# Graph layer and mixture of experts on one core: 37 early columns for 33, unrolled edge loops, and normalised rows stored from a ring of four

**Profile.** How to read it: one execution, slowest core, us unless ns; L and a number is a source line. 1 busy time by engine, 2 the same in 40 slices (tenths; PEclk the granted TensorE clock), 3 DMA queues, 4 the chain that set the end, 5 groups by cost and what they waited for, 6 DMA issues and landing times. The chain is left out here.

```text
span 1082.5 us, 18606 instructions
## 1 busy us (share of the span) xinstructions
PE 727.8 (67%) x4067; PEld 485.1 (45%) x4068; DVE 690.0 (64%) x1624; ACT 488.1 (45%) x1030; POOL 642.9 (59%) x587
## 2 busy tenths in 40 slices
PE   3943443444444445576665497179999999999995
PEld 2622222222222222333333375147777777777773
DVE  3775876777778767666666477935555555555553
ACT  2534434543554345444544143235554545454552
POOL 7757777777777777777777441224443443344342
PEclk9965555555555555555555598579999999999998
DMA  8876787777877887766676384922222222222210
GB/s 245 269 262 221 240 295 283 238 267 263 290 258 233 293 286 238 248 222 225 219 234 211 114 278 148 357 70 39 36 37 41 37 42 44 40 40 44 39 15 1
DMA packets 80121, 188.41 MB, mean 174 GB/s; under 512 B 14275, under 2 KB 44954, under 8 KB 77782
## 3 DMA queue, kind: packets, MB, share of 16 engines
q1 hardware_dynamic: 45764, 114.00, 29.8%
q0 software_dynamic: 32272, 71.54, 25.3%
q10 hardware_dynamic: 2050, 2.49, 0.8%
HBM read 105.30 MB, written 84.57 MB: 175 GB/s over the span
## 5 line engine op out<-in xcount | busy, mean ns | idle before, releaser
L627 POOL DMA_INDIRECT arena<-h_rows,arena x383 | 419.1, 1094 | 124.2 <-issue 81.4
L1030 DVE SCALAR_TENSOR_TENSOR arena<-arena 128x256 f32<-128x256 f32 x416 | 199.4, 479 | 156.6 <-ACT arena L770 147.4
L770 ACT ACTIVATE arena<-arena 128x256 f32<-128x256 f32 x416 | 192.3, 500 | 205.2 <-DMA arena<-h_rows,arena 203.1
L1449 POOL DMA_INDIRECT xs<-ffn_in,q_tok x56 | 58.5, 1044 | 189.6 <-ACT xs L1532 188.4
L1626 PE MATMUL ps<-arena,xs 128*128 x1344 | 156.2, 273 | 2.3 <-DVE xs L1564 2.3
L1602 PE MATMUL ps<-arena,xs 128*128 x672 | 156.7, 384 | 0.9 <-DVE xs L1545 0.9
L1626 PEld LDWEIGHTS ps<-arena,xs 128*128 128x128 f16 x1344 | 130.3, 98 | 31.9 <-issue 7.6
L1564 DVE SCALAR_TENSOR_TENSOR xs<-ps,sh,xs 128x512 f16<-128x512 f32 x112 | 78.9, 746 | 86.9 <-ACT xs L1525 86.9
L1516 ACT ACTIVATE xs<-xs 128x512 f32<-128x512 f32 x112 | 70.6, 630 | 102.7 <-DVE xs L1555 101.2
L1456 POOL DMA_INDIRECT out_dram<-xs,q_tok x56 | 88.6, 1583 | 33.0 <-ACT xs L1532 17.0
L1290 PE MATMUL ps<-ident,arena 128*128 128x128 f32 x66 | 22.7, 448 | 114.9 <-DVE arena L1016 114.9
(11 more groups left out here) (260 smaller groups left out, 1086.5 us busy)
## 6 DMA issues: line engine op xcount, KB each, us to landing
running_max<-arena SPq DMA_DIRECT2D x104, 512.0 KB
arena<-in_L_ffn_W_dram SPq DMA_DIRECT2D x16, 1024.0 KB, 6.5
w_parts<-arena SPq DMA_DIRECT2D x8, 1024.0 KB
arena<-h_rows,arena POOLq DMA_INDIRECT x383, 3.6
arena<-w_parts SPq DMA_DIRECT2D x5, 1024.0 KB, 7.1
arena<-in_L_ffn_b_dram SPq DMA_DIRECT2D x1, 4096.0 KB, 14.7
early_columns<-arena SPq DMA_DIRECT2D x4, 896.0 KB, 4.6
ffn_in<-arena SPq DMA_DIRECT2D x1, 3300.0 KB, 11.8
```

The lines of the kernel that those rows point to most:

```text
L627: pool.indirect_dma_start(gath[:, s, :], None, h_dram, bass.IndirectOffsetOnAxis(index, 0), bounds_check=last_h, oob_is_err=False)\
L770: act.activation(run[:, k, s, :], gath[:, s, :], ACT.Copy, scale=col(w_e, g * G + s)).then_inc(s_scaled, 1)
L1030: dve.scalar_tensor_tensor(out=run[:, k, s, :], in0=before, scalar=col(flag, g * G + s), in1=run[:, k, s, :], op0=ALU.add, op1=ALU.max).th ...
```

**Old kernel.**

| what | us |
|---|---|
| median of 3 runs (lowest, highest) | 1084.57 (1082.95, 1085.04) |
| the profiled execution, its span | 1084.26, 1082.5 |
| row gathers of the edge stage on GpSimd, busy; idle before them, of that issue | 419.1; 124.2, 81.4 |
| first add of a node tile; last normalisation | 618.02; 668.82 |
| GpSimd's subtraction for the distances, start and busy time of the two | 684.19, 7.76 |
| ScalarE's root of one column in the node stage, mean | 0.294 |
| start and busy time of the clear of the token buffers; start of the first token gather | 704.09, 0.98; 705.33 |
| DMA share and rate, 617 to 640 us | 0.81, 261 GB/s |
| DMA share and rate, 680 to 700 us | 1.07, 398 GB/s |
| granted TensorE clock, 60 to 617 us; 640 to 660 us | 0.50 to 0.51; 1.00 |

**Computes.**

```python
x = x + gnn(layernorm(x), edge_weight, src, dst, ...)
x = x + ffn(layernorm(x), Wg, bg, W1, b1, W2, b2)

def gnn(feat, weight, src, dst, W_pool, b_pool, W_self, b_self, W_neigh, b_neigh):
    h = relu(feat @ W_pool.T + b_pool)
    neigh = segment_max(h[src] * weight, dst, num_segments=3125)      # 0 where a node has no edge
    return feat @ W_self.T + b_self + (neigh @ W_neigh.T + b_neigh)

def ffn(xf, Wg, bg, W1, b1, W2, b2):                                  # 8 experts, hidden size 1024
    top_w, top_i = top_k(xf @ Wg + bg, 2)
    w_dense = sum(one_hot(top_i, 8) * softmax(top_w)[..., None], axis=1)
    out = zeros_like(xf)
    for e in range(8):
        h = gelu(xf @ W1[e] + b1[e])
        out = out + w_dense[:, e:e + 1] * (h @ W2[e] + b2[e])
    return out
```

**Change tried.** The second column of a group comes early from group 14 on instead of group 18 on: 37 early columns, and 379 gathers of h rows. The group loops of SyncE, ScalarE, VectorE and TensorE are unrolled; those of GpSimd stay loops. In the node stage the normalised rows go into a ring of four and are stored tile by tile; five of the eight rows of b1 are loaded between them and three behind, instead of all after the routing; VectorE adds tile n, inverts n-1, takes statistics of n, normalises n-1 and joins the statistics of n; ScalarE's and TensorE's work on the normalised rows comes one tile later. The routing weights are stored by themselves. ScalarE makes the distances of the second one-hots, tile by tile, in place of a subtraction on GpSimd. The token buffers are moved to a place of their own and cleared before the routing ends.

```diff
@@ -64,7 +64,7 @@
 FEW, MANY = len(FEW_SLOTS), len(MANY_SLOTS)
-FIRST_MANY = 2 * (NEXP + 1)
+FIRST_MANY = 14
 PRE_COLS = tuple(g * G + s for g in range(1, GROUPS)
...
@@ -83,9 +83,16 @@
-def pre_at(group, few):
-    return group - 1 if few else (FIRST_MANY - 1) * FEW + (group - FIRST_MANY) * MANY
+def pre_slots(group):
+    if not 1 <= group < GROUPS:
+        return ()
+    return FEW_SLOTS if group < FIRST_MANY else MANY_SLOTS
+def pre_at(group):
+    return sum(len(pre_slots(g)) for g in range(1, group))
...
@@ -415,11 +421,12 @@
         oh_row = xs_flat[:, 0:ROWS].bitcast(F16).rearrange("p (c t j) -> p c t j", c=2, t=NT)
-        distance = xs_flat[:, ROWS + NT * MOE_TILES:ROWS + NT * MOE_TILES + ROWS // 2].bitcast(F16)\
-            .rearrange("p (t j) -> p t j", t=NT)
+        TG_AT = ROWS + NT * MOE_TILES + 8
+        tg = xs_flat[:, TG_AT:TG_AT + RING * XW].rearrange("p (u d) -> p u d", d=XW)
         oh_col = xs_flat[:, ROWS:ROWS + NT * MOE_TILES].bitcast(F16).rearrange("p (c t j) -> p c t j", c=2, t=NT)
         W2_EVERY = 4
-        W_LOADS = EARLY + 3
+        W_LOADS = EARLY + 2 + NEXP
+        B1_DURING = tuple(range(5, NT, 4))
         TG, TR, TT, TQ = 2, 3, 1, 0
...
@@ -428,10 +435,10 @@
-            for it in turns(eng, NEXP):
+            for it in range(NEXP):
                 body(it, BOTH)
             body(NEXP, REST)
-            with eng.Fori(NEXP + 1, GROUPS // 2 - 1) as it:
+            for it in range(NEXP + 1, GROUPS // 2 - 1):
                 body(it, NONE)
...
@@ -524,17 +524,19 @@
                 load_early(0, FEW)
-                for it in turns(sp, LAST):
-                    body(it, BOTH)
-                body(LAST, BOTH)
-                body(NEXP, REST)
-                with sp.Fori(NEXP + 1, GROUPS // 2 - 1) as it:
-                    body(it, NONE)
-                body(GROUPS // 2 - 1, END)
+                groups(sp, body)
                 for k in range(2):
+                def keep_x2(n):
+                    sp.wait_ge(s_x2, n + 1)
+                    sp.dma_start(tile_of(x2_v, n)[:, 0:D], x2_ring[:, n % XR, :]).then_inc(s_x2s[n % XR], 16)
+                def load_b1(e):
+                    sp.dma_start(b1_s[:, e, :], b1[e:e + 1, :].rearrange("e h -> (e h)").partition_broadcast(P))\
+                      .then_inc(s_w, 16)
+                sp.wait_ge(s_js, 16)
                 for n in range(NT):
...
@@ -548,14 +550,21 @@
                           .then_inc(s_w, 16)
+                    if n in B1_DURING:
+                        load_b1(B1_DURING.index(n))
+                    if n:
+                        keep_x2(n - 1)
+                keep_x2(NT - 1)
+                for e in range(len(B1_DURING), NEXP):
+                    load_b1(e)
                 sp.wait_ge(s_wd, 1)
-                sp.dma_start(x2_v, x2_all).then_inc(s_x2s, 16)
+                sp.dma_start(x2_v[:, :, D:XW], cand).then_inc(s_wds, 16)
                 sp.wait_ge(s_hf, 1)
+                sp.wait_ge(s_wds, 16)
                 sp.dma_start(w2_p[:, EARLY:NEXP - LATE], w2_split[EARLY:NEXP - LATE].rearrange("e p k -> p e k"))\
                   .then_inc(s_w, 16)
-                sp.wait_ge(s_x2s, 16)
-                sp.dma_start(b1_s.rearrange("p e h -> p (e h)"),
-                             b1.rearrange("e h -> (e h)").partition_broadcast(P)).then_inc(s_w, 16)
+                for r in range(XR):
+                    sp.wait_ge(s_x2s[r], 16 * len(range(r, NT, XR)))
                 sp.wait_ge(s_x1s, 16 * NT)
...
@@ -660,13 +669,8 @@
                           allow_small_or_imprecise_dtypes=True).then_inc(s_z, 1)
-                pool.wait_ge(s_z, 1)
                 pool.wait_ge(s_x1s, 16 * NT)
-                pool.wait_ge(s_hf, 1)
-                for a, b in HALVES:
-                    each = [P, b - a, P]
-                    pool.tensor_tensor(distance[:, a:b, :], half_h[:, 0, 1, a:b].unsqueeze(2).to_broadcast(each),
-                                       iota_h[:, :].unsqueeze(1).to_broadcast(each), ALU.subtract).then_inc(s_ds, 1)
+                pool.memset(tg[:, :, :], 0.0).then_inc(s_tok0, 1)
...
@@ -799,20 +802,25 @@
                 evac_n(0)
-                for n in range(NT + 1):
-                    if n:
+                for n in range(NT + 2):
+                    if 1 <= n <= NT:
                         deviation(n - 1)
                         evac_n(n + 1)
-                    if n:
-                        evac_x2(n - 1)
+                    if n >= 2:
+                        evac_x2(n - 2)
                 act.wait_ge(s_dif, 1)
                 act.activation(th, th, ACT.Tanh, scale=0.5).then_inc(s_th, 1)
+                act.wait_ge(s_z, 1)
+                act.wait_ge(s_x1s, 16 * NT)
+                act.wait_ge(s_hf, 1)
                 for h, (a, b) in enumerate(HALVES):
-                    act.wait_ge(s_ds, h + 1)
-                    act.activation(distance[:, a:b, :], distance[:, a:b, :], ACT.Abs).then_inc(s_da, 1)
+                    for n in range(a, b):
+                        last = act.activation(oh_row[:, 1, n, :], iota_h[:, :], ACT.Abs, scale=-1.0,
+                                              bias=low_second[:, n:n + 1])
+                    last.then_inc(s_da, 1)
                     act.wait_ge(s_da, h + 1)
-                    act.activation(oh_row[:, 1, a:b, :], distance[:, a:b, :], ACT.Relu, scale=-1.0,
+                    act.activation(oh_row[:, 1, a:b, :], oh_row[:, 1, a:b, :], ACT.Relu, scale=-1.0,
                                    bias=ones[:, 0:1]).then_inc(s_or, 1)
...
@@ -1105,22 +1113,34 @@
                     dve.wait_ge(s_rstd2, n + 1)
-                    dve.tensor_scalar(x2_all[:, n, 0:D], xs[:, n, 0:D], mean_var2[:, n, 0:1], rstd2[:, n:n + 1],
+                    if n >= XR:
+                        dve.wait_ge(s_x2p, n - XR + 1)
+                        dve.wait_ge(s_x2s[n % XR], 16 * (n // XR))
+                    dve.tensor_scalar(x2_ring[:, n % XR, :], xs[:, n, 0:D], mean_var2[:, n, 0:1], rstd2[:, n:n + 1],
                                       ALU.subtract, ALU.mult).then_inc(s_x2, 1)
                     dve.tensor_tensor(xs[:, n, 0:D], xs[:, n, 0:D], ps[:, 4 + n % 2, 0:D], ALU.add).then_inc(s_x1, 1)
+                def statistics2(n):
                     dve.wait_ge(s_x1, n + 1)
                     dve.bn_stats(st2[:, n, :], xs[:, n, 0:D]).then_inc(s_nst, 1)
+                def join2(n):
                     dve.wait_ge(s_nst, n + 1)
                 for n in range(NT + 1):
+                    if n < NT:
+                        add(n)
                     if n:
                         invert(n - 1)
+                    if n < NT:
+                        statistics2(n)
+                    if n:
                         norm(n - 1)
                     if n < NT:
-                        add(n)
+                        join2(n)
                 link = linker(dve, s=s_r, count=qr)
...
@@ -1157,7 +1177,7 @@
                 link(dve.tensor_tensor(prod, oh, w12.unsqueeze(3).to_broadcast([P, 2, NT, NEXP]), ALU.mult))
-                dve.tensor_tensor(x2_all[:, :, D:XW], prod[:, 0], prod[:, 1], ALU.add).then_inc(s_wd, 1)
+                dve.tensor_tensor(cand, prod[:, 0], prod[:, 1], ALU.add).then_inc(s_wd, 1)
                 dve.wait_ge(s_wd, 1)
...
@@ -1182,6 +1202,7 @@
                 link(dve.tensor_scalar(half_i[:, 1], slot_i, 7, None, ALU.arith_shift_right))
+                dve.tensor_copy(low_second, half_i[:, 0, 1])
                 dve.tensor_copy(half_h, half_i).then_inc(s_hf, 1)
...
@@ -1379,15 +1400,15 @@
                 turn(0)
-                for n in range(NT + 2):
+                for n in range(NT + 3):
                     if n + 1 < NT:
                         product(n)
-                    if 1 <= n <= NT:
-                        turn2(n - 1)
-                    if n >= 2:
-                        gate(n - 2)
+                    if 2 <= n < NT + 2:
+                        turn2(n - 2)
+                    if n >= 3:
+                        gate(n - 3)
                 pe.wait_ge(s_mem, 1)
...
@@ -1442,7 +1462,6 @@
                 last_tok = pool.to_reg(N - 1)
-                pool.memset(tg[:, :, :], 0.0).then_inc(s_tok0, 1)
                 pool.wait_ge(s_tok0, 1)
```

More of the change, by code:

```diff
@@ L73 @@
 PRE_STORES = ((8, 0, 7), (14, 7, 14), (20, 14, 21), (24, 21, 28), (NT, 28, NPRE))
-HR = 4
+HR, XR = 4, 4
 X_CHUNKS = ((0, 5), (5, 10), (10, 15), (15, 20), (20, NT))
@@ L178, in gnn_moe @@
         at[0] = B1_AT
-        x2_all = carve([NT, XW])
-        at[0] = B1_AT
         vrow = carve([D])
@@ L194, in gnn_moe @@
         x2T = carve([2, KD, P])
+        x2_ring = carve([XR, D])
         st2 = carve([NT, 6])
@@ L215, in gnn_moe @@
         half_h = carve([2, 2, NT], F16)
+        low_second = carve([NT])
         code_h = carve([NT + 1], F16)
@@ L398, in gnn_moe @@
         s_x2 = sem("x2_ready")
-        s_x2p, s_x2T, s_x2s = sem("x2_transposed"), sem("x2T_ready"), sem("x2_stored")
```

(32 more changed lines are left out.)

**Predicted.** Three serial stretches were touched: edge stage paced by GpSimd's gathers, node stage by TensorE and DMA, routing by VectorE's comparisons. -5.6 + 2 - 5 - 1.3 = -9.9, so 1074.7 us; range 1066 to 1082.

**Effect.** The edit saved 1.6% of the run time.

The kernel after takes 1068.3 us (median of 4 runs, 1063.31 to 1069.5) beside 1084.8 us of the kernel before in the same session (median of 4, 1082.95 to 1085.04): 16.5 us less. The ratio, taken over all the runs and not from the medians, is 0.9843 (95% interval 0.981 to 0.9876), so 1.6% faster. The profiled execution took 1069.5 us, its span 1067.8 us; the two profiled spans differ by 14.7 us.

What follows compares the result with a forecast made beforehand.

Steps and rivals of the forecast that it cites:

- four gathers go, at 1.40 us each, so 5.6 us less: Edge stage: GpSimd's row gathers set the pace, one every 1.40 us, so four fewer save 5.6 us.
- The input gathers cost nothing: Before the edge stage: four added input gathers, 1.3 us each, fit inside GpSimd's 7.76 us wait for stored rows.
- The node stage: 2 us more, net: Node stage: at most 4 us gained by VectorE's new order, against added stores and bias loads; net 2 us more.
- TensorE was taken as a floor: Node stage: TensorE, busy 18.76 us of 20, leaves at most 0.15 us a tile, 4 us, to gain.
- DMA engines full: Node stage: moved stores and bias loads raise the DMA share from 0.78 to 1.09, so normalisation waits at times.
- its way to a slower kernel: Node stage: stores queue behind weight and bias loads, some 15 us net more, 1087 us; slower given 0.06.
- The routing stretch: 5 us less by the distances, 1.3 by the clear: Routing: ScalarE's distances replace GpSimd's subtraction beside VectorE's comparisons, 5 us less; buffer clear leaves the token gather's path, 1.3 less.
- The expert stage is unchanged: Expert stage, after the first token gather: no change in time.

**Why the time fell by more than was forecast.**

The forecast was 1074.7 us, 9.9 less than before, range 1066 to 1082; 1068.3 us lies in the range, 6.4 us below the forecast, and the gain was 16.5 us by the medians. The direction was right, and one term of the sum, the edge stage, was mis-sized: 5.6 us forecast, 12.1 measured.

**The main cause of the gain is the edge stage.** It gives 12.1 of the 14.7 us between the two profiled spans: 5.2 us because four row gathers are gone, and 6.8 because those left were held up less by VectorE. The routing stretch gives 6.1, and the node stage takes 2.5 back.

**The failed step: "four gathers go, at 1.40 us each, so 5.6 us less".** This took the pace of the 379 gathers that stay for unchanged. The pace of 1.40 us is no constant of a gather. It is 1.00 us for the gather, 0.30 us between two, and a stretch that only some have. Four gathers are worth 5.2 us by that, and two kernels with loops, alike but for 33 or 37 early columns, differ by 5.1 us at equal stretch. The other 6.8 us of the edge stage came from the stretch, which fell from 36.1 us in the profile of before to 29.3 after. Most of it falls on the 56 or 57 gathers that overlap one of VectorE's 64 low-part operations of the weight split: 25.0 us before and 18.2 after, 0.44 and 0.32 us each, while the other gathers have 0.03 us each in both. One end of a group in the kernel before (timeline; start, length, engine):

```profile
261.65 2.33 POOL L627 DMA_INDIRECT arena<-h_rows,arena  x1 [0.30 <-issue]
261.65 0.73 DVE L978 SCALAR_TENSOR_TENSOR arena<-arena,wsc 128x512 f16<-128x512 f32 x1
262.31 0.39 DVE L1024 TENSOR_SCALAR arena<-xs,mean_var,rstd 128x256 f32 x1
262.63 0.47 DVE L1030 SCALAR_TENSOR_TENSOR arena<-arena 128x256 f32<-128x256 f32 x1
```

and one in the kernel after:

```profile
257.61 1.15 POOL L636 DMA_INDIRECT arena<-h_rows,arena  x1 [0.30 <-issue]
257.80 0.27 DVE L956 TENSOR_REDUCE wm<-ps 1x1 f32<-1x128 f32 x1
258.00 0.73 DVE L986 SCALAR_TENSOR_TENSOR arena<-arena,wsc 128x512 f16<-128x512 f32 x1
258.66 0.40 DVE L1032 TENSOR_SCALAR arena<-xs,mean_var,rstd 128x256 f32<-128x256 f32 x1
```

The first starts at the same time as a low part (261.65 both), the second 0.39 us before one. All 9 gathers over 2 us in the kernel before, and all 3 after, start within 0.01 us of a low part in the dense end of a group, and each lasts 2.32 to 2.33 us; no other lasts over 1.9. The nine hold 12.0 us of the stretch, the three 4.0. Both kernels have the same 64 low parts of 0.74 us each, so it is how the two sequences fall together that made the stretch smaller, and the prediction had no term for it. That VectorE's operations are what stretches gathers was shown by doing each low part twice, the extra one into an unused buffer: the stretch rose to 52.2 us, the stage by 22.8 us, and the kernel took 1086.8 us. The Trainium skill, "SBUF — State Buffer", section "SBUF: two separate sides", says that VectorE and GpSimd share a pair of SBUF ports as an exclusive lock: a VectorE operation in a two-port mode takes it and keeps GpSimd from writing DMA descriptors, and one with two SBUF inputs contends with a GpSimd operation that reads SBUF. The stretched gathers agree with such a lock. In the kernel with doubled low parts a gather lasted 1.83 us beside low parts and one fold into the running maximum, which have two SBUF inputs, and a reduction of 0.15 us, with no tensor_scalar or copy there, so those aren't needed; whether the low parts or the folds between them hold the gathers up, no run separated.

**How much of the stretch the change itself moved is only partly settled.** With its 37 columns and unrolled loops three kernels of the same edge code had 28.9, 29.3 and 30.2 us of stretch, and 3, 3 and 5 gathers over 2 us; with 33 columns, or with loops, three kernels had 33.4 to 33.5 us, and 7 to 10 such gathers. So some 4 us seem to go with the two together, by one profile of each: with 33 columns and the loops unrolled the kernel took 1073.83 us, 0.9915 of before. The last 2.7 us are between the profile of before (36.1 us) and that of the kernel with 33 columns and loops (33.4), whose edge stages do the same work; their cause stays open. Unrolling with 33 columns is worth nothing that shows: the gathers took 531.75 us unrolled and 531.86 looped.

**"The input gathers cost nothing": right.** The wait they fill went from 7.76 to 2.40 us, and the stage started at 61.82 instead of 61.98 us.

**"The node stage: 2 us more, net": right in sum (2.5), wrong in both parts.** Part of that is luck: six profiles with the same node stage gave 51.1 to 56.5 us, 0.3 to 5.7 more than before. TensorE was taken as a floor because it was 18.76 us busy of 20, which left 0.15 us a tile. VectorE's new order brought 0.35: 1.70 us a tile for 2.05. TensorE's busy time was 1.92 us a tile before and 1.50 in five tiles without a wait after, so its records had held waits, and a busy share near 1 was no floor. Over 24 tiles, from the first add to the last, 1.70 us would be 40.8 us, but they took 51.1: 10.3 us went to waits for the ring and what follows them. The waits themselves are 7.4 us in seven; the granted clock, at 0.97 over the stage before, was 0.70 between 615 and 624 us (0.50 from 618.80 on, after TensorE had been busy for 1.63 of 3.80 us), and a pair of transposes that takes 0.38 us at full clock took 0.69. The reason given for the waits, DMA engines full, was not shown to be the main one: without any load of b1 in the stage, 2.5 MB less, it still took 51.14 us and the kernel 1068.27 us, though the DMA share was still 0.90 there. Of the seven waits 3.2 us were for a store issued behind the 1 MB load of the biases b2, 2.8 behind 1 MB loads of weights and 1.4 behind loads of b1; without the latter three waits were left, 4.7 us, each for a store issued right behind a 1 MB load, one of b2 and two of weights. The prediction had this queueing as its way to a slower kernel, at over half a microsecond a tile; waits and what follows them came to 0.4 us a tile (10.3 us), and the new order paid for 8.4 of it.

The Trainium skill, "DMA: Bandwidth & Descriptors", section "Queues, rings and completion order", says that each SDMA engine takes the descriptors of one issuer's ring in order. The waits agree: in the kernel with b1 loaded late a store issued at 622.96 us, behind a weight load of 622.48, landed after 7.39 us and was what the normalisation that started at 630.48 had waited for, while a store issued at 638.21, with no load issued for 8.9 us, landed after 2.30 us. No run moved the loads themselves.

**"The routing stretch: 5 us less by the distances, 1.3 by the clear": right in sum, the clear half its size.** Together 6.1 us were measured. The comparison beside the distances gave 5.3. The clear gave only 0.6: the first token gather had started 1.80 us after its indices were complete and now starts 1.21 us after, so most of what surrounds the clear stayed. With the subtraction put back on GpSimd the stretch took 35.55 us instead of 30.45, and the comparison beside it 6.94 us instead of 1.62. ScalarE's small distances took 3.61 us for twelve, as estimated.

**"The expert stage is unchanged": right.** It took 377.80 us after and 375.2 to 379.1 in the six variants, whose expert code is the same; a spread of that size, 3.9 us, is in every comparison of whole times here.

**What to carry to other kernels.**

Where an engine paces a stage, split its mean interval into the shortest one and what is added to some instances, and look what the other engines do beside those: the first part is what a removed instruction returned here, the second moved by more. A matmul engine that was busy for 94% of a dependent chain was no floor here, since its records held the chain's own gaps; reorder and see. A small store that a ring of four has to wait for is better not issued right behind a 1 MB load, as the order of issue and the landings suggest; no run tried it.

**What the runs showed of the hardware that I had not expected.**

- An indirect gather of 1.00 us lasts 2.33 us when it starts within 0.01 us of a certain VectorE operation in a dense run, in 45 of 45 cases over seven profiles, and 1.15 us when it starts 0.39 us earlier; doubling 64 operations of 0.74 us, 47 us of VectorE's time, cost GpSimd 22.9 us, nearly half of it.
- GpSimd's f16 subtraction of 128x1536 and 128x1664 elements (7.76 us for both) made a pair of VectorE comparisons of 128x672 take 6.94 us instead of 1.62.
- Around a wait of 3.23 us in the node stage the mean granted clock was 0.70 over 9 us, half of full from 618.80 to 624.00, and the three tiles there took 4.53, 3.66 and 2.99 us, 6.1 us more than three at 1.70: a short stall cost about twice its length.
